# Sharing the right operands between two shifted left operands, and one of seven products in fp32 without a split

**Trace summary.** One profiled execution on the slowest core, in us unless ns is written; L12 is line 12 of the kernel. 1 busy time (PEld: TensorE's weight loads), 2 busy tenths in 40 slices (PEclk: granted clock), 3 DMA queues, 4 the chain that ended last, 5 costly groups with the idle time before them and its releaser, 6 DMA issues.

```text
span 1036.0 us, 14659 instructions
## 1 busy us (share of the span) xinstructions
PE 840.7 (81%) x4480; PEld 680.5 (66%) x4480; DVE 704.2 (68%) x1144; ACT 519.3 (50%) x1052; POOL 507.3 (49%) x500
## 2 busy tenths in 40 slices
PE   1117788888979798989888898979798979888898
PEld 0015577676858586767767676858686767676675
DVE  3528676777777777778787777777777777776222
ACT  2014455555555546455555545555556455556444
POOL 6777777757473737373746557473747200000000
PEclk9998788797989888898989797988888898989999
DMA  6288877586887778777877786867778767740000
GB/s 210 49 198 164 209 147 215 141 183 170 177 186 164 191 169 189 175 191 152 205 158 168 182 191 163 190 179 169 196 166 191 162 184 171 213 128 21 5 5 1
DMA packets 183415, 163.78 MB, mean 158 GB/s; under 512 B 104252, under 2 KB 122276, under 8 KB 182440
## 3 DMA queue, kind: packets, MB, share of 16 engines
q1 hardware_dynamic: 167464, 158.75, 58.3%
q0 software_dynamic: 15872, 4.09, 8.5%
HBM read 147.12 MB, written 20.49 MB: 162 GB/s over the span
## 4 chain that ended last, share of the span: by engine, by line
PE 44%; DVE 20%; issue 12%; ACT 8%; DMA 7%; SPq 5%; POOL 3%; ACTq 0%; DVEq 0%
DVE ZL L485 9%; PE gl L645 8%; DVE Z L479 8%; PE acc L598 6%; PE acc L599 5%; PE acc L600 5%; DMA xq<-X 4%; PE turn L636 4%; ACT HTH L379 3%; POOL X L345 3%; SPq L264 3%; PE turn L638 3%; PE turn L637 3%; DMA LEFT<-xq 2%; PE xt L617 2%
## 5 line engine op out<-in xcount | busy, mean ns | idle before, releaser
L345 POOL DMA_INDIRECT X<-tbl,idx x496 | 507.1, 1022 | 303.3 <-DMA idx<-ids 155.7
L363 ACT ACTIVATE ZH<-Z 117x512 fp32r<-117x512 f32 (+1 forms) x448 | 281.1, 631 | 366.3 <-DVE Z L479 360.4
L479 DVE TENSOR_TENSOR Z<-lp,Z 117x512 f32<-117x512 f32 (+1 forms) x448 | 305.7, 682 | 18.0 <-DMA Z<-xq 18.0
L485 DVE TENSOR_TENSOR ZL<-Z,ZH 117x512 fp32r<-117x512 f32 (+1 forms) x448 | 306.3, 684 | 15.8 <-ACT ZH L363 15.5
L598 PE MATMUL acc<-ZH,W0H 117*128 117x512 f32 (+1 forms) x448 | 222.9, 498 | 50.3 <-DVE ZL L485 50.1
L599 PE MATMUL acc<-ZL,W0H 117*128 117x512 f32 (+1 forms) x448 | 196.2, 438 | 0.0
L600 PE MATMUL acc<-ZH,W0L 117*128 117x512 f32 (+1 forms) x448 | 194.1, 433 | 0.0
L636 PE MATMUL turn<-XB,HTH 128*128 128x320 f32 x256 | 103.7, 405 | 96.2 <-ACT G L385 68.5
L645 PEld LDWEIGHTS gl<-G,W 128*128 128x128 f32 x1248 | 152.1, 192 | 7.3 <-issue 0.9
L645 PE MATMUL gl<-G,W 128*128 128x128 f32 x1248 | 156.7, 276 | 0.0
L598 PEld LDWEIGHTS acc<-ZH,W0H 117*128 117x128 f32 (+1 forms) x448 | 98.7, 220 | 76.1 <-DVE ZL L485 41.7
(11 more groups left out here) (86 smaller groups left out, 566.3 us busy)
## 6 DMA issues: line engine op xcount, KB each, us to landing
Z<-xq SPq DMA_DIRECT2D x384, 234.0 KB
xq<-xq SPq DMA_DIRECT2D x16, 936.0 KB
LEFT<-xq SPq DMA_DIRECT2D x192, 78.0 KB
XB<-X SPq DMA_DIRECT2D x256, 40.0 KB
Z<-xq SPq DMA_DIRECT2D x64, 156.0 KB
X<-tbl,idx POOLq DMA_INDIRECT x496
xq<-X SPq DMA_DIRECT2D x16, 312.0 KB, 8.4
OB<-hibd SPq DMA_DIRECT2D x16, 250.0 KB
```

Of the source, the lines that this page charges most:

```text
L345: nc.gpsimd.indirect_dma_start(out=X[:, t % 2, i * D:(i + 1) * D], out_offset=None, in_=tables[f], in_offset=bass.IndirectOffsetOnAxis(ap= ...
L363: A(ZH[0:ROWS[j], n % NH, :], Z[0:ROWS[j], n % NZ, :], ACT.Copy).then_inc(zh_done, 1)
L479: TT(z, lp[u % 2][0:ROWS[j], :], z, ALU.mult).then_inc(z_done, 1)
L485: TT(ZL[0:ROWS[j], n % NH, :], Z[0:ROWS[j], n % NZ, :], ZH[0:ROWS[j], n % NH, :].bitcast(F32), ALU.subtract).then_inc(zl_done, 1)
```

**Starting point.**

| what | before |
|---|---|
| median of 3 runs (lowest to highest) | 1036.86 us (1026.94 to 1037.99) |
| the profiled execution: time, span | 1037.82 us, 1036.0 us |
| busy: TensorE, VectorE, ScalarE, GpSimd | 840.7, 704.2, 519.3, 507.3 us |
| 120 to 870 us: TensorE's granted clock, DMA share, GB/s | 0.87, 0.76, 177 |
| DMA moved in the whole span | 163.78 MB |
| HBM read, written | 147.12 MB, 20.49 MB |

**Computes.**

```python
# e: (2048, 39, 16) rows gathered from 39 tables; W0 -> (128, 39, 39), W1 -> (128, 39, 128)
x0, h, outs = e, e, []
for W in (W0, W1):
    h = jnp.einsum('bfd,bqd,hfq->bhd', x0, h, W)
    outs.append(h)
z = jnp.sum(jnp.concatenate(outs, axis=1), axis=2)           # (2048, 256)
h = jnp.concatenate([z, dense_ctx], axis=1)                  # (2048, 272)
h = jnp.maximum(h @ W_top1 + b_top1, 0.0)
h = jnp.maximum(h @ W_top2 + b_top2, 0.0)
y = h @ W_top3
```

**Change tried.** The rows kept in DRAM for a tile go from 156 (the 39 four times) to 58 (the 39 and the first 19 again). A chunk has two left operands, with the fields shifted by 0 and by 3, each loaded in one transfer, and four right operands instead of seven, each 39 rows loaded three (once two) times over by a broadcast; three of them are used with both left operands. The right operands have buffers of their own (R). Of each chunk's seven products the one with 78 rows (step 3) is left as fp32 and multiplied with fp32 weights in one matmul instruction; the other six keep the split in three passes. The first tile is written in three parts (and its first 19 rows a second time) straight from X, without the copy inside DRAM. XB is loaded for each chunk, in three buffers; G has room for six chunks instead of four; the second layer's 39 matmuls stand in 14 steps instead of 6, and the constants of the schedule move. The tables of the one-hot fields are laid out the other way round on the host. In the order of SyncE, a tile's write, its repeat and the wait for it now stand behind the loads of the tile's last chunk. The diff, cut to its core:

```diff
-OFF = (4, 7, 10, 13, 16, 19, 0)
-J = len(OFF)
+SHIFT = (0, 3)
+OFF = (5, 11, 17, 19)
+NRT = len(OFF)
+SIDE = (0, 0, 0, 0, 1, 1, 1)
+PART = (0, 1, 2, 3, 0, 1, 2)
+J = len(SIDE)
 FULL = ROT * F
-ROWS = (FULL,) * (J - 1) + (2 * F,)
-PERIODS = 4
-QROWS = PERIODS * F
+ROWS = tuple(2 * F if k == 3 else FULL for k in PART)
+MORE = 19
...
+WHOLE = 3
+NSPLIT = NU * (J - 1)
+
+NR = 2 * NRT
...
+NR = 2 * NRT
+NZ = 4
 NH = 6
+NXB = 3
+NGB = 6
...
 
-HT_AT = (13, 18, 24, 31)
-G_AT = ((15, 15, 16, 16), (20, 20, 21, 21), (26, 26, 27, 27), (33, 33, 34, 34))
-X1_AT = 5
-OFF_AT = (1, 8)
+HT_AT = (10, 17, 24, 31)
+G_AT = ((12, 12, 13, 13), (19, 19, 20, 20), (26, 26, 27, 27), (33, 33, 34, 34))
+X1_AT = 4
...
 OUT1_AT = 35
-L2_AT = (37, 38, 39, 40, 41, 42)
-L2_END = (7, 14, 21, 27, 33, 39)
+L2_AT = (36, 37, 38, 39, 42, 43, 44, 45, 46, 49, 50, 51, 52, 53)
+L2_N = (3, 3, 1, 2, 4, 4, 4, 1, 2, 4, 4, 4, 1, 2)
+L2_LAST = (36, 37, 38, 39, 40, 41, 42, 43)
+L2_LAST_N = (5, 5, 5, 5, 5, 5, 5, 4)
...
+            def write_first():
+                for k, (first, end) in enumerate(FIRST):
+                    if k == 0:
+                        sp.wait_ge(off_done, NQ)
+                    sp.wait_ge(first_gathered[k], 16 * (end - max(first, NOFF)))
+                    sp.dma_start(*rows_of(0, first, first, end)).then_inc(xq_written, 16)
+                    if k == 0:
+                        sp.dma_start(*rows_of(0, F, 0, MORE)).then_inc(xq_written, 16)
 
             def write_rows(t):
                 sp.wait_ge(off_done, NQ * (t + 1))
...
+                sp.dma_start(*rows_of(t, 0, 0, F)).then_inc(xq_written, 16)
 
             def repeat_rows(t):
-                sp.wait_ge(xq_written, 16 * (t + 1))
-                once = xq[t, 0:F, :].rearrange("f c -> (f c)").rearrange("(k n) -> k n", k=16)
-                more = xq[t, F:QROWS, :].rearrange("(o f) c -> o (f c)", f=F).rearrange("o (k n) -> k o n", k=16)
-                sp.dma_start(more, once.unsqueeze(1).broadcast_to((16, PERIODS - 1, F * P * D // 16))).then_inc(xq_ready, 16)
...
+            def load_left(u, s):
                 t, c = u // CPT, u % CPT * COLS
-                at_least(sp, left_copied, u - 1)
-                at_least(sp, x1_filled, u - 1)
-                for k in range(ROT):
-                    sp.dma_start(LEFT[F * k:F * k + F, u % 2, :],
-                                 xq[t, k:k + F, c:c + COLS]).then_inc(left_loaded[u % 2], 16)
-
-            def load_right(n):
-                u, j = n // J, n % J
+                at_least(sp, left_copied[s], u - 1)
+                if s == 0:
+                    at_least(sp, x1_filled, u - 1)
+                first = xq[t, SHIFT[s]:SHIFT[s] + F, c:c + COLS]
+                turns = bass.AP(tensor=first.tensor, offset=first.offset, ap=[[P * D, ROT], [P * D, F], [1, COLS]])
+                sp.dma_start(LEFT[0:FULL, s, u % 2, :],
+                             turns).then_inc(left_loaded[s][u % 2], 16)
+
+            def load_right(u, k):
...
                 t, c = u // CPT, u % CPT * COLS
-                at_least(sp, zl_done, n - NZ + 1)
-                sp.dma_start(Z[0:ROWS[j], n % NZ, :],
-                             xq[t, OFF[j]:OFF[j] + ROWS[j], c:c + COLS]).then_inc(right_loaded[n % NZ], 16)
-
-            def load_blocks(h):
-                sp.wait_ge(x1_low, 2 * h + 2)
-                at_least(sp, g_filled, 2 * NG * (h - 1))
-                gs = slice(h % 2 * 2 * NG, h % 2 * 2 * NG + 2 * NG)
+                n = NRT * u + k
+                at_least(sp, z_done, J * (u - 2) + LAST_USE[k])
+                times = 2 if k == 3 else ROT
+                sp.dma_start(R[0:F * times, n % NR, :],
+                             xq[t, OFF[k]:OFF[k] + F, c:c + COLS].unsqueeze(0).broadcast_to((times, F, COLS))
+                             ).then_inc(right_loaded[n % NR], 16)
+
+            def load_blocks(u):
+                sp.wait_ge(x1_low, u + 1)
+                at_least(sp, g_filled, NG * (u - NXB + 1))
+                gs = slice(u % NXB * NG, u % NXB * NG + NG)
                 for e in range(NB):
...
+            for u in range(NU):
+                t, c = u // CPT, u % CPT
+                load_left(u, 0)
+                load_right(u, 0)
+                load_right(u, 1)
+                load_left(u, 1)
+                load_right(u, 2)
+                load_right(u, 3)
+                if u >= 1:
+                    load_blocks(u - 1)
+                if c == 2 and t + 3 < NT:
                     load_hib(t + 3)
-                if s == 19:
-                    load_blocks(2 * t)
-                if s == 24 and t + 1 < NT:
+                if c == CPT - 1 and t + 1 < NT:
                     write_rows(t + 1)
-                if s == 26 and t + 1 < NT:
                     repeat_rows(t + 1)
-                if s == 27:
-                    if t < NT - 1:
...
                     sp.wait_ge(off_done, NQ * NT)
                     sp.dma_start(WT1, wt1[0:2 * P, :].rearrange("(t p) m -> p t m", p=P)).then_inc(s_wt1, 16)
 
-            load_blocks(2 * NT - 1)
+            load_blocks(NU - 1)
             for c in range(NC):
                 if c < 2:
-                    sp.wait_ge(left_copied, NU)
+                    sp.wait_ge(left_copied[0], NU)
                     sp.wait_ge(x1_filled, NU)
                 else:
                     sp.wait_ge(zt_low, 2 * c - 2)
                 for r in (HH, LH, HL):
-                    sp.dma_start(LEFT[r:r + DENSE, c % 2, :],
+                    sp.dma_start(LEFT[r:r + DENSE, 0, c % 2, :],
                                  denset[:, c * BC:(c + 1) * BC]).then_inc(s_dense[c % 2], 16)
                 if c >= 1:
                     sp.wait_ge(m_drained, UNITS * c)
@@ -339,33 +402,37 @@
         def _(pool):
             for t in range(NT):
...
+            def copy_left(u, s):
+                act.wait_ge(left_loaded[s][u % 2], 16 * (u // 2 + 1))
+                at_least(act, z_done, J * (u - 1) + ENDS[s])
+                A(lp[s][0:FULL, :], LEFT[0:FULL, s, u % 2, :], ACT.Copy).then_inc(left_copied[s], 1)
 
             def high(n):
-                j = n % J
+                j, k = n % J, split_of(n)
                 act.wait_ge(z_done, n + 1)
-                at_least(act, z_used, n - NH + 1)
-                A(ZH[0:ROWS[j], n % NH, :], Z[0:ROWS[j], n % NZ, :], ACT.Copy).then_inc(zh_done, 1)
+                if k >= NH:
+                    act.wait_ge(z_used, product_of(k - NH) + 1)
+                A(ZH[0:ROWS[j], k % NH, :], Z[0:ROWS[j], k % NZ, :], ACT.Copy).then_inc(zh_done, 1)
...
             def drain_g(u, g):
                 act.wait_ge(g_filled, NG * u + g + 1)
-                at_least(act, l2_filled, u // CPT)
-                b = u % CPT * CB + NB * g
+                at_least(act, l2_filled, (u - NGB) // CPT + 1)
+                b = u % NGB * CB + NB * g
                 A(G[:, :, b:b + NB], turn[(g + 1) % 2][:, 0:FX * NB].rearrange("p (b f) -> p f b", b=NB),
                   ACT.Copy).then_inc(g_drained, 1)
 
             def first_output(t):
                 act.wait_ge(g_drained, CPT * NG * (t + 1))
-                A(ZT[:, 0, t * P:(t + 1) * P], G[:, F, :], ACT.Copy).then_inc(out1_done, 1)
...
             def multiply(n):
                 u, j = n // J, n % J
-                if j == 0:
-                    dve.wait_ge(left_copied, u + 1)
-                dve.wait_ge(right_loaded[n % NZ], 16 * (n // NZ + 1))
-                z = Z[0:ROWS[j], n % NZ, :]
-                TT(z, lp[u % 2][0:ROWS[j], :], z, ALU.mult).then_inc(z_done, 1)
+                s, k = SIDE[j], NRT * u + PART[j]
+                if j == 0 or s != SIDE[j - 1]:
+                    dve.wait_ge(left_copied[s], u + 1)
+                if s == 0:
+                    dve.wait_ge(right_loaded[k % NR], 16 * (k // NR + 1))
+                if j == WHOLE:
+                    at_least(dve, z_used, n - 2 * J + 1)
+                    z = ZW[:, u % 2, :]
+                else:
+                    at_least(dve, zl_done, split_of(n) - NZ + 1)
+                    z = Z[0:ROWS[j], split_of(n) % NZ, :]
+                TT(z, lp[s][0:ROWS[j], :], R[0:ROWS[j], k % NR, :], ALU.mult).then_inc(z_done, 1)
 
             def low(n):
-                j = n % J
-                dve.wait_ge(zh_done, n + 1)
-                at_least(dve, z_used, n - NH + 1)
-                TT(ZL[0:ROWS[j], n % NH, :], Z[0:ROWS[j], n % NZ, :], ZH[0:ROWS[j], n % NH, :].bitcast(F32),
+                j, k = n % J, split_of(n)
+                dve.wait_ge(zh_done, k + 1)
+                if k >= NH:
+                    dve.wait_ge(z_used, product_of(k - NH) + 1)
+                TT(ZL[0:ROWS[j], k % NH, :], Z[0:ROWS[j], k % NZ, :], ZH[0:ROWS[j], k % NH, :].bitcast(F32),
...
                         pick(t, q)
-                if 1 <= i <= NS:
+                if 1 <= i <= NS and (i - 1) % J != WHOLE:
                     low(i - 1)
                 if i % SPT == 0 and i // SPT + 2 < NT:
...
             def layer1(n):
```

(197 more changed lines are left out.)

71 lines of the change are left out of this document (33 added, 38 removed).

**Predicted.** Between 120 and 870 us no engine was taken as full; time went in the hand-over between three in-order engines. Sum: 1037 - 45 (G, second layer) - 35 (VectorE, bytes, clock) + 9 (fp32) - 14 (start) = 952 us, range 900 to 1005.

**After the run.** Run time went up by 55.0%.

The changed kernel takes 1605.42 us (median of 4 runs, 1604.05 to 1606.62), against 1037.42 us (4 runs) for the kernel before on the same chip: the ratio is 1.5505, 95% interval 1.5398 to 1.5612.

The account below looks back on a forecast made before the run.

Parts of the forecast that it names:

- a quarter fewer bytes: DMA loads: a quarter fewer bytes, counted with the lighter VectorE and a better clock as 35 us saved.
- a better clock: TensorE's granted clock, 0.87 between 120 and 870 us, was to improve; part of the joint 35 us.
- The second-layer step: TensorE's wait on ScalarE's drain of G: six buffers and a second layer over fourteen steps remove some 45 us.
- the lighter VectorE: The unsplit product takes one subtraction of 0.68 us off VectorE per chunk; part of the joint 35 us.
- its wait for ScalarE's HTH: VectorE's 92.9 us behind ScalarE's HTH was to shrink where TensorE's bursts shrink; no separate size given.
- The fp32 product: On TensorE, three passes (0.70 us) become one fp32 product of about 0.84 us: +0.14 us per chunk, +9 us.
- The start: Before the first product: repeat (4.97 us) leaves the chain, writing in parts saves perhaps 3 us, less to load; 14 us.
- The way to slower that was named: SyncE's write, repeat and load row ending 6 us late in each of 16 tiles: about 1055 us; slower by over 1%, 0.06.

**Why the prediction was wrong.**

The prediction was 952 us (900 to 1005), faster with a chance of 0.88; measured were 1605.42 us against 1037.42.

**The main cause is how the wide loads are spread over the DMA engines.** The change writes a load of 117 rows as 3 x 39 (or 78 as 2 x 39) with the small dimension outermost. By the counts of 4-byte packets in eight traces such a load runs on 3 (or 2) of the 16 engines, where 117 rows as one dimension run on 13. Two engines then take 234 packets of 2 KB per chunk at a median of 84 ns each, 19.7 us, and SyncE, held up behind them, needed 20.7 us for a chunk inside a tile (28.5 us across a tile's end, 768.00 to 796.50 us); the kernel before took 13.8 us per chunk. With the same bytes loaded in pieces of 39 rows the kernel took 1101.24 us; with the loads left three-dimensional and repeating, but the 39 fields outermost, 1084.49 us, which gives back 521 of the 568 us. And the kernel before, with 123 rows per load (3 x 41) instead of 117 (13 x 9), went to 1761.4 us, while 126 rows (14 x 9) left it at 1034.18 us.

**The step that failed: a quarter fewer bytes were counted as a gain of the DMA, and the new shape of the loads at nothing.** The sum had 35 us for a lighter VectorE, fewer bytes and a better clock, and no wait for loads. The bytes did fall (120.24 MB against 163.78), but from 120 to 870 us TensorE waited 341.1 us for the left operand, against at most 1.3 us before, while the mean share of the 16 engines fell from 0.76 to 0.37: a few engines had the work, and the others little. The prediction read the size of the loads in the diff, not their shape. The better clock did not come either: it fell from 0.87 to 0.73, and was 0.89 once the loads were spread with the fields outermost.

**The second-layer step failed too.** It put 45 us on room in G, the buffer of the second layer's input: TensorE waited 59.4 us in 120 to 870 us for ScalarE's drain into G, and the reason was taken to be that the second layer still read the old tile. The trace of the kernel before does not show that reason. In the same stretch ScalarE itself stood waiting ahead of its drains for 7.2 us in all, and only for TensorE's turning (us in total, times, longest):

```profile
ACT G L385 <- PE turn L638: 7.2, 20, 0.4
```

With six buffers of G and the loads spread, the fields outermost, TensorE's wait was 75.5 us in the same stretch. At 557 us of that run ScalarE's drain stands behind the rounding of a later product, for which it waits on VectorE. In the changed kernel itself, where all engines wait for loads, TensorE's wait for the drain was 1.1 us in the whole run.

**Right in size, but without a gain that shows: the lighter VectorE.** About 0.7 us per chunk was forecast, and with the loads spread VectorE was busy for 9.6 us per chunk instead of 10.4. But its wait for ScalarE's HTH (the turned H, rounded), which was to shrink, rose from 92.9 to 126.7 us in 750 us, about 0.8 us per chunk. What it was spared in work it spent in waiting; no run took the unsplit product away alone, so this is a reading of the trace.

**The fp32 product was sized right.** Two records 0.43 us apart per product make 0.86 us, against 0.84 forecast, in place of three passes of 0.23 us.

**The start was sized wrong.** 14 us were forecast: the repeat gone, a shorter write, and less to load first. The first two came, for SyncE began to load at 47.20 us instead of 54.32. The third did not: the first product reached TensorE at 65.46 us instead of 62.99, because ScalarE copies the second left operand ahead of the first rounding, and had it only 13.9 us after the issue of its load. With the fields outermost the first product came at 58.92 us, a gain of 4 us.

**The way to slower that was named was real, and not the main one.** Write, repeat and load in one row on SyncE at a tile's end were given up to 6 us in each of 16 tiles, with a time of about 1055 us (952 + 16 x 6 is 1048). With the loads spread and the fields outermost, TensorE waited 39.1 us in 750 us for the rows that it turns, 27.9 of them right behind a tile's end: 2.3 us per tile, 6.9 at the longest. Over 16 tiles that is some 37 of the 50 us by which this version is still behind the kernel before. No run took this row away, so it stays a reading of the trace, and the cause of the 50 us stays open.

**What to carry to other kernels.**

Before counting the bytes of a load, look at its outermost dimension. Here 39, 117 and 126 rows spread a load over 13 or 14 DMA engines; a leading 2 or 3 (a broadcast, a few rotations) left all but 2 or 3 of them without a part in it, and so did 123 rows. In a profile this looks like a long wait for transfers at a low DMA share, with loads on the issuing queue that take several times longer than the first of their row. And a wait for an engine's drain is by itself no evidence about the buffer that it drains into; look at what that engine waited for and did just before.

**What the runs showed of the hardware.**

The number of rows alone moved a kernel by 70%: 1034.18 us with 126 rows per load, 1761.4 us with 123. A packet of 2 KB took a median of 84 ns whether 3 or 13 engines carried the load. From that, an estimate: a load of 117 rows needs 39 x 84 ns = 3.3 us on 3 engines and 9 x 84 ns = 0.8 us on 13; SyncE's longest issues of one load in the changed kernel, 3.2 to 3.8 us, are near the former. The reading of these rows is that a load whose engines still have work queued keeps the issuing queue itself waiting, so that the loads behind it wait too, whatever engines they run on: between 700 and 800 us the first of eight block loads took 3.06 to 3.74 us to issue, most of the others 0.59 us.
